# Order of fetches, and two jobs moved between engines, at the seam of a two-layer kernel

**Trace summary.** How to read it: one execution, slowest core, us unless ns; L and a number is a source line. 1 busy time by engine, 2 the same in 40 slices (tenths; PEclk the granted TensorE clock), 3 DMA queues, 4 the chain that set the end, 5 groups by cost and what they waited for, 6 DMA issues and landing times.

```text
span 564.6 us, 9203 instructions
## 1 busy us (share of the span) xinstructions
PE 468.9 (83%) x2698; PEld 330.3 (58%) x2698; DVE 397.5 (70%) x1118; ACT 263.7 (47%) x629; POOL 299.3 (53%) x283
## 2 busy tenths in 40 slices
PE   1899968999999999999741647888898989698964
PEld 1899957878988988999620313343333434333333
DVE  5998786117677888788847814987877775877582
ACT  0335754666656656666310517454626364516000
POOL 6000007645565656671017787789898989446100
PEclk9999988899999999999966659799989999979795
DMA  8992001292744773731522210001011010000000
GB/s 182 250 300 71 1 0 43 42 276 81 206 126 134 209 216 67 215 38 40 183 75 51 54 39 1 0 21 36 25 33 34 22 48 10 0 20 19 0 20 19
DMA packets 57903, 45.26 MB, mean 80 GB/s; under 512 B 9632, under 2 KB 54176, under 8 KB 57856
## 3 DMA queue, kind: packets, MB, share of 16 engines
q1 hardware_dynamic: 51248, 33.27, 20.5%
q0 software_dynamic: 4544, 9.32, 7.3%
q10 hardware_dynamic: 2064, 2.10, 1.1%
HBM read 35.17 MB, written 9.50 MB: 79 GB/s over the span
## 4 chain that ended last, share of the span: by engine, by line
PE 50%; POOL 26%; DVE 10%; issue 7%; DMA 3%; ACT 2%; SPq 1%; POOLq 0%; ACTq 0%; DVEq 0%
PE psum L708 12%; PE psum L697 12%; POOL w_sb L480 12%; POOL xg_all L519 4%; PE psum L791 4%; PE psum L560 3%; PE psum L561 3%; POOL big L519 3%; PE psum L662 2%; POOL rstd L502 2%; POOL toep L519 2%; PE psum L684 2%; PE psum L795 2%; POOL y_all L490 1%; DMA toep<-impulse_responses 1%
## 5 line engine op out<-in xcount | busy, mean ns | idle before, releaser
L447 POOL DMA_INDIRECT xt<-rows,source x62 | 61.3, 988 | 115.2 <-DVE source L1224 65.1
L480 POOL DMA_INDIRECT w_sb<-slots_out,pos x64 | 69.8, 1091 | 46.5 <-DMA slots_out<-xt 27.9
L708 PEld LDWEIGHTS psum<-w_sb,mid 128*128 128x128 f32 x624 | 75.6, 192 | 2.0
L697 PE MATMUL psum<-xT,mid 128*128 128x256 f32 x312 | 75.9, 387 | 0.7 <-ACT mid L922 0.5
L708 PE MATMUL psum<-w_sb,mid 128*128 x624 | 75.8, 275 | 0.0
L1380 DVE TENSOR_TENSOR toep<-psum,xn_all 128x1024 f32<-128x1024 f32 x32 | 38.3, 1214 | 39.2 <-PE psum L791 20.2
L933 ACT ACTIVATE mid<-psum,b_sb 128x256 f32<-128x256 f32 x156 | 61.6, 478 | 5.5 <-PE psum L697 1.6
L697 PEld LDWEIGHTS psum<-xT,mid 128*128 128x128 f32 x312 | 57.5, 195 | 7.9 <-issue 1.5
L560 PE MATMUL psum<-big 128*128 128x128 f32 (+5 forms) x224 | 46.9, 293 | 12.9 <-POOL big L405 11.9
L561 PE MATMUL psum<-big 128*128 128x128 f32 (+2 forms) x224 | 45.2, 285 | 0.0
L560 PEld LDWEIGHTS psum<-big 128*128 128x128 f32 x224 | 36.1, 203 | 13.1 <-POOL big L401 11.8
(11 more groups left out here) (211 smaller groups left out, 1011.5 us busy)
## 6 DMA issues: line engine op xcount, KB each, us to landing
big<-impulse_responses SPq DMA_DIRECT2D x4, 2048.0 KB, 11.0
toep<-impulse_responses SPq DMA_DIRECT2D x3, 2048.0 KB, 12.2
w_sb<-in_w SPq DMA_DIRECT2D x8, 512.0 KB, 8.4
slots_out<-xt SPq DMA_DIRECT2D x7, 512.0 KB, 4.0
x_all<-in_x SPq DMA_DIRECT2D x4, 512.0 KB, 6.2
rows<-xn_all SPq DMA_DIRECT2D x4, 512.0 KB, 5.7
toep<-impulse_responses ACTq DMA_DIRECT2D x1, 2048.0 KB, 8.0
out_x<-mid SPq DMA_DIRECT2D x8, 256.0 KB, 2.3
```

What stands on the lines that cost most here:

```text
L447: pool.indirect_dma_start(out=xt(j)[:, q, :], out_offset=None, in_=xn_dram.ap(), in_offset=bass.IndirectOffsetOnAxis(ap=source[:, MQ * j + ...
L480: pool.indirect_dma_start(out=dst[:, t, :], out_offset=None, in_=slots_out.ap(), in_offset=bass.IndirectOffsetOnAxis(ap=pos[:, k, t:t + 1] ...
L697: last = mm(bank[h][:, MW * c:MW * c + MW], w1s[:, j % 2, f:f + P], xT[:, j % 2, :], start=True, stop=True)
L708: last = mm(bank[2 + j % 2][:, P * q:P * q + P], hT[:, j % 2, c, P * q:P * q + P], w2_sb[:, bass.ds(e, 1), c, :].rearrange("p a d -> p (a ...
```

**Starting point.**

| what | value |
|---|---|
| median of three runs | 565.78 us |
| profiled execution, its own time | 566.29 us |
| its span in the profile | 564.6 us |
| PE busy | 468.9 us (83%) |
| DVE busy | 397.5 us (70%) |
| POOL busy | 299.3 us (53%) |
| ACT busy | 263.7 us (47%) |
| chain that ended last, by engine | PE 50%, POOL 26%, DVE 10%, issue 7%, DMA 3%, ACT 2% |
| POOL fetches L480 | x64, 69.8 us, mean 1091 ns |
| POOL outer products L519 into one half of the buffers | x16, 39.9 us, mean 2511 ns |

**Reference program.**

```python
xn = layernorm(x)
# recurrence (first layer): gate, linear state recurrence, layer norm with gamma, beta
xg = xn * sigmoid(xn @ Wg.T + bg)
y = recurrence(xg; A, Bp, Cp, Dp) + xg
a = (y - mean(y)) * rsqrt(var(y) + 1e-5) * gamma + beta
# experts: every token goes to 2 of 8
h = gelu(xn @ w1[e] + b1[e]); r = xn + h @ w2[e] + b2[e]
out[e] = (r - mean(r)) * rsqrt(var(r) + 1e-6) * egamma[e] + ebeta[e]
m = sum_e gates[e] * out[e]          # the two gates of a token sum to 1
x = x + a + m
# second layer: linear attention (16 heads of 8) and a low-rank FFN
xn = layernorm(x)
Q, K = feature(xn @ Wq), feature(xn @ Wk); V = xn @ Wv
KV = cumulative sum over tokens of K[d] * V[e]   # the outer products
x = x + (Q . KV / (Q . cumsum(K))) @ Wo + bo + ffn(xn)
```

**Patch.** The recurrence's beta is added to the eight experts' betas, once, on POOL, ahead of the experts (a token's two gates sum to 1, so the sum is the same); the eight additions on DVE to the residual rows are gone. The copies that bring 16 channels into place are on ACT instead of DVE: the first two after the last reversal, the others behind each convolution's eviction, the last ahead of the issue of the last impulse-response load. POOL fetches three groups instead of four before the first group's outer products; the fourth group is fetched behind them, and the later ones stay where they were.

```diff
+            pool.wait_ge(s_w_in, 16 * 12)
+            pool.tensor_tensor(ebet, ebet, bet_bc[:, :].rearrange("p (a d) -> p a d", a=1).broadcast_to([P, E, D]), ALU.add)\
+                .then_inc(s_ebet_ready, 1)
             pool.wait_ge(s_xn_out, 64)
             pool.wait_ge(s_source_ready, 1)
             for j in range(4):
                 fetch(j)
-            pool.wait_ge(s_w_in, 16 * 12)
...
-            for t in range(TILES // 2):
-                gather(t)
+            def gathers(g):
+                for t in range(GT * g, GT * g + GT):
+                    gather(t)
+
+            for g in range(3):
+                gathers(g)
             outer(0, 0)
             outer(0, 1)
             roots(1, 3 * GT)
             outer(0, 2)
             base(2)
             outer(0, 3)
+            gathers(3)
...
-                if n <= 4:
-                    for t in range(GT):
-                        gather(TILES // 2 + GT * (n - 1) + t)
+                if n + 3 < GROUPS:
+                    gathers(n + 3)
...
+            def channels(g):
+
+                if g > 1:
+                    act.wait_ge(s_ssm_done, g - 1)
+                else:
+                    act.wait_ge(s_rev_ready, GROUPS)
+                copy(xc[g % 2][:, :, :], xg_all[:, :, bass.ds(CHD * g, CHD)].rearrange("p t d -> p d t")).then_inc(s_xc_ready, 1)
...
+                if j == 5:
+                    channels(0)
+                    channels(1)
                 if j in CONV_AFTER:
                     convolved(CONV_AFTER[j])
+                    channels(CONV_AFTER[j] + 2)
...
             convolved(5)
+            channels(7)
             toeplitz(act, 7)
...
-            def channels(g, b):
-
-                v.tensor_copy(xc[b][:, :, :], xg_all[:, :, bass.ds(CHD * g, CHD)].rearrange("p t d -> p d t")).then_inc(s_xc_ready, 1)
-
-            def shifted(g):
-
-                xs = x_all[:, GT * g:GT * g + GT, :]
-                v.tensor_tensor(xs, xs, bet_bc[:, :].rearrange("p (a d) -> p a d", a=1).broadcast_to([P, GT, D]), ALU.add).then_inc(s_bet_added, 1)
...
+            dve.wait_ge(s_ebet_ready, 1)
             for j in range(MTILES):
                 residual(j)
                 if not j:
                     responses()
-                if j == 6:
-                    dve.wait_ge(s_rev_ready, GROUPS)
-                    channels(0, 0)
-                    channels(1, 1)
...
-                if j in BACK_AFTER:
-                    g = BACK_AFTER[j]
-                    dve.wait_ge(s_ssm_done, g + 1)
-                    channels(g + 2, g % 2)
-                    if g < 4:
-                        shifted(2 * g)
-                        shifted(2 * g + 1)
-
             roots(MTILES - 1, 1)
-            dve.wait_ge(s_ssm_done, 6)
-            channels(7, 1)
             scaled(MTILES - 1)
...
-            dve.wait_ge(s_bet_added, GROUPS)
             dve.wait_ge(s_y_ready, GROUPS)
```

More of the change, by code:

```diff
@@ L279, in two_layer_kernel @@
         s_fold_ready = sem("fold_ready")
-        s_bet_added = sem("bet_added")
+        s_ebet_ready = sem("ebet_ready")
         s_cumk_ready = sem("cumk_ready")
```

**Outcome.** Change in run time: -1.1%.

| | before | after |
|---|---|---|
| median of four runs each, us | 565.81 (565.73 to 567.64) | 560.07 (559.1 to 560.76) |
| ratio, 95% interval | | 0.989 (0.9865 to 0.9915) |
| profiled execution, its own time, us | 566.29 | 559.1 |
| its span, us | 564.6 | 557.3 |
| PE / DVE / ACT / POOL busy, us | 468.9 / 397.5 / 263.7 / 299.3 | 468.0 / 385.0 / 270.2 / 300.2 |

POOL is as busy as before; the kernel is 5.7 us faster because POOL waits less. In the kernel before, POOL's first fetch is

The account below looks back on a forecast made before the run. It took TensorE in the experts, then the second layer's chain through POOL, to set the end. 0.5 + 5.4 - 0.9 - 0.5 = 4.5 us faster gave 561.3 us, range 558.5 to 564.6.

Parts of the forecast that it names:

- The main cause: POOL's order: with eight fetches fewer ahead, the first outer product begins near 323.6 instead of 334.18, 10.6 us earlier.
- The idle time as the measure of the gain: POOL before the second group's outer products: returning fetches fill waits of 2.79 and 2.64 us, gaining 5.4 us.
- The earlier last store: Between experts and second layer: a copy off DVE stops delaying the last tile's scaling and store, gaining 0.5 us.
- The price of the fetches beside DVE's work: POOL's fetches: slowed beside DVE's work, an estimated 0.9 us taken back from the gain.
- The copies on ACT: Experts: ACT copies reach TensorE for 0.5 us taken back, ACT having 7.02 us free in 19.
- The strongest way to a slower kernel: After convolutions, ACT copies delay TensorE's transposes and hidden tiles, costing 9.4 us: 569.3 us; slower given 0.07.
- 5.9 us of gain: Whole kernel: 0.5 us from the earlier last store and 5.4 us from POOL's filled waits, before deductions.
- 1.4 of them: Deductions: 0.9 us for fetches slowed beside DVE's work and 0.5 us for ACT copies reaching TensorE in the experts.

**Why the prediction was right, and where its terms were off.**

The prediction was 561.3 us, 4.5 us faster; measured were 560.07 us and 5.7 us.

**The main cause: fetches moved into POOL's idle time.** Right, and shown. With POOL's new order alone, and the channel copies and beta additions left on DVE, the kernel before took 559.36 us; with the order undone and everything else of the change kept it took 564.51 us, not told apart from before. Before the change POOL made 32 fetches ahead of its first outer product, and later waited 2.79 and 2.64 us for DVE's features and variances. Eight fetches, 10.0 us of POOL's work, now stand where those waits were. The first outer product moved by 11.6 us, but the inverse root behind the second group's outer products by only 5.6 us, and that is what the kernel kept. When the eight fetches were left out altogether, the waits came back with 2.79 and 2.64 us and only 3.9 of the 10.0 us came off the median time (4.1 in the trace, up to that inverse root), so they do lie mostly in idle time.

**The idle time as the measure of the gain, 5.4 us.** Right. The first outer product was forecast to start 10.6 us earlier (the terms given for it, eight fetches of 1.25 us and 0.5 us, make 10.5), and not this but the 5.4 us of waits was taken as the gain. It also said that the waits would not return, as the work of DVE that ends them moves 10.6 us earlier too. The second group's first feature tile came 10.0 us earlier, and the variances 14.2 us: two steps of DVE ahead of them, which had taken 2.55 and 2.45 us beside POOL's outer products, took 0.68 and 0.19 us beside its fetches. The forecast did not have this second part, and the waits stayed away with 7 us to spare.

**The earlier last store, 0.5 us, for the copy ahead of the last scaling.** Not confirmed as a gain. In the profiled execution the fetches began 0.8 us earlier (292.86 against 293.69). DVE's last scaling began only 0.3 us earlier, at 288.84 against 289.11, and the store landed after 1.80 instead of 2.37 us. In the run with the order undone, which has the same copies, they began at 294.43. The kernel after with only the copies back on DVE took 560.49 us against 560.07. Whatever the copies give, it is below what these runs resolve.

**The price of the fetches beside DVE's work, 0.9 us taken back.** No row was given for this estimate, and at the moved fetches it did not occur: the eight took 10.0 us from 340.90 to 350.90, their normal pace. What got slower is the first inverse root. Its two steps take 0.28 and 2.31 us in the kernel before and 1.06 and 3.10 us after, 1.57 us together, because POOL's outer products now meet DVE's scan and the multiplication behind it (see the last section). That this price is not far from the 0.9 us is luck.

The start of the second group's outer products, at 350.90 instead of 353.54, can be added up: 11.60 earlier at the first outer product, less 10.17 for the fetches and the gap ahead of them, less 1.57 for the slow root, plus 2.79 for the wait that went: 2.65 us, and 353.54 less 350.90 is 2.64. The 11.60 are in their turn 0.83 for fetches that began earlier and 10.77 for 24 fetches (29.72 us from the first of them to the outer product) in place of 32 (40.49 us). At 1.25 us each the eight are 10.0, and the other 0.77 are single fetches of 1.00 to 1.30 us in the kernel before, where after the change all 24 take 0.94 to 0.99. From 350.90 to the inverse root behind, the second wait of 2.64 us goes and the outer pair takes 4.87 instead of 5.31 us, which brings the 5.6 us.

**The copies on ACT, 0.5 us taken back in the experts.** Left open in its size. Over the six profiled executions the last expert product ended at 273.27, 273.48 and 274.29 us with the copies on DVE, and at 273.93, 274.21 and 275.19 us with them on ACT: 0.8 us later in the mean, but the two sets overlap. What is seen in the rows: each takes 1088 ns on ACT against 602 ns on DVE, and TensorE waited 0.46 us on ACT behind the first two, which are made back to back. The strongest way to a slower kernel, in which ACT holds TensorE up after every convolution, did not occur. In the whole of the experts TensorE's listed waits for ACT's hidden tiles are 1.1 us, two times, against 0.3 us before, and 0.3 us again with only the copies back on DVE.

**Why the time came lower than forecast.** The forecast had 5.9 us of gain and took 1.4 of them back. On POOL the gain is 5.6 us behind the moved fetches and 6.05 us where it next waits for another engine, so the 1.4 us were not lost there. That 5.9 came so near is in part luck, as the slow root (1.57 us) was made up for by the quicker fetches, the quicker outer pair and the earlier start, none of them sized so in the forecast. The medians say 5.7 us, with an interval of the ratio that spans 4.8 to 7.6 us. The profiled executions say 7.3, and the 1.25 us beyond 6.05 is the last stretch, where both kernels have the same work: eight matmuls there took 6.71 us before and 5.67 us after, because TensorE's granted clock rose from 0.50 to 1.00 about 6.1 us into them before and about 4.0 us after. No part of the change was seen to set this.

**What to carry to other kernels.**

When work is moved from the front of an engine that is the limit to a place further on, as here, the gain is not the time by which its next step starts earlier (11.6 us) but the idle time that the moved work fills (5.4 us): add up that engine's waits up to and just behind the new place. Check what each of those waits ends on: here it was DVE work that itself moved earlier, so the waits did not return. Two engines that disturb each other meet in new pairs after such a move, so look at the operations on both sides of it, not only at the moved one.

**What the runs showed of the hardware.**

Where an outer product on POOL and a scan on DVE met, they did not run together: the scan finished only after the products. In the kernel before, the scan ran beside a fetch:

```profile
324.71 1.19 DVE L1391 TENSOR_TENSOR_SCAN etab<-scan_mask,xn_all 128x512 f32<-128x512 f32 x1
```

In the kernel after, DVE's timeline has

```profile
323.25 5.26 DVE L1388 TENSOR_TENSOR_SCAN etab<-scan_mask,xn_all 128x512 f32<-128x512 f32 x1
328.55 1.03 DVE L1392 TENSOR_TENSOR etab<-xn_all,etab 128x512 f32<-128x512 f32 x1
```

Its 5.26 us begin just after POOL's outer pair (322.58) and end at 328.51, about one scan's length (1.09 us) after the pair ended at 327.42. POOL's next small step, issued at 327.51, then takes 1.06 instead of 0.28 us and ends at 328.57, with the scan; the power behind it, issued at 328.65 beside DVE's multiplication, takes 3.10 instead of 2.31 us. The other kernels show the same: where the outer products stand at the scan, it took 5.15 us (the order alone), 4.85 us (the copies back on DVE) and 6.11 us (the fourth group left out), and the two steps of the root 1.06 and 3.10 or 3.11 us each time; with the order undone the scan took 1.19 us and the steps 0.28 and 2.31 us. The Trainium skill, page "SBUF — State Buffer", section "SBUF: two separate sides", says that DVE and GpSimd share one port pair, and that either a GpSimd instruction or, against one that reads SBUF, a DVE instruction with two SBUF inputs takes it for its whole duration while the other engine blocks. These rows agree, with the scan held back until both outer products had ended. None of the runs takes the collision away by itself, so its price on the kernel's time was not isolated; on POOL it is the 1.57 us of the two steps.

A copy that reads 128x512 values with the inner step across tiles took 1088 ns on ACT and 602 ns on DVE, while ACT's copies of 128x512 from PSUM in the same kernel took 0.58 us (132.4 to 133.9 in its timeline).
